# A graph-network block on one core: last z products interleaved with their sums, VectorE held until the last scatter is issued, x tiles 8 to 11 turned earlier

## The diff under test

Four things move; what is computed stays the same. (1) TensorE's last z products were done for all four tiles, feature chunk by feature chunk, and then the four sums; now the last two chunks are ordered so that tile 3 is complete first, and its sum comes before the last products of tiles 1 and 0. ScalarE and VectorE split the z tiles in that order, and copy out the first sum between them. (2) VectorE's subtractions for x tiles 4 to 7 and for W4 wait for a semaphore that GpSimd raises behind the issue of its last scatter; GpSimd's first node-stage additions wait for W4's low parts. (3) SyncE loads x tiles 8 to 11 before the wait on the last scatter, and three loads of x for the residual go behind the table rows; VectorE turns tiles 8 to 11 at the end of the edge stage instead of between the first blocks. (4) `w4_product(3)` now stands ahead of `w3_block(8)` on TensorE, and ScalarE rounds tiles 8 and 9 after block 3.

```diff
--- before.py
+++ after.py
@@ -262,6 +262,7 @@
     distance_last = nc.alloc_semaphore("distance_last")
     moved_last = nc.alloc_semaphore("moved_last")
     add_row_ready = nc.alloc_semaphore("add_row_ready")
+    last_issued = nc.alloc_semaphore("last_issued")
     turned_node = nc.alloc_semaphore("turned_node")
     xt_split_even = nc.alloc_semaphore("xt_split_even")
@@ -456,9 +457,8 @@
             sp.wait_ge(w_split, XC + 1 + 3 * KC)
             for k in range(RING):
                 load_again(0, 0, k)
-            sp.wait_ge(w_split, XC + 1 + 4 * KC)
-            for k in range(RING, 7):
-                load_again(0, 0, k)
+            for k in range(8, 12):
+                load_x(0, 0, k)
             sp.wait_ge(added, 16 * ET)
             for mb in range(KC):
                 cols = slice(mb * P, (mb + 1) * P)
@@ -466,7 +466,10 @@
                              pre[0:RING * P, cols].rearrange("(j p) d -> p j d", p=P)).then_inc(pre_in[mb], 16)
             for k in range(RING, 8):
                 load_pre(0, 0, k)
-            for k in range(8, 14):
+            sp.wait_ge(w_split, XC + 1 + 4 * KC)
+            for k in range(RING, 7):
+                load_again(0, 0, k)
+            for k in range(12, 14):
                 load_x(0, 0, k)
             for k in range(8, 10):
                 load_pre(0, 0, k)
@@ -691,9 +694,9 @@
             for i in range(GT):
                 add_last(i)
+            pool.memset(unread_i, 0).then_inc(last_issued, 1)
             pool.wait_ge(loaded_rows, 48)
-            pool.wait_ge(xt_split, RING)
-            pool.wait_ge(xt_split_even, RING)
+            pool.wait_ge(w_split, XC + 1 + 4 * KC)
             x_plus_b4(0, 0, 0)
             x_plus_b4(0, 0, 1)
             x_plus_beta(0, 0, 0)
@@ -942,20 +945,18 @@
                 w2_block(g, 2)
                 w2_block(g, 3)
-            def z_tiles_last():
+            def z_part_last(c, j):
                 g = NG - 1
-                for c in range(KC):
-                    pe.wait_ge(mish_split, NB * g + KC + c + 1)
-                    for j in reversed(range(GT)):
-                        if c == 0 and j >= 2:
-                            pe.wait_ge(vn_ready, NB * g + 2 * KC - j)
-                        elif c == 0:
-                            pe.wait_ge(agg_ready, GT * (g - 1) + 2 - j)
-                        mm = split_matmul(pe, ps[0:LE, z_bank(g, j), :], [m[:, c, j, 0:LE] for m in mt],
-                                          [w[:, c, :] for w in w3b], c == 0, c == KC - 1)
-                        if c == KC - 1:
-                            mm.then_inc(z_done, 1)
+                pe.wait_ge(mish_split, NB * g + KC + c + 1)
+                if c == 0 and j >= 2:
+                    pe.wait_ge(vn_ready, NB * g + 2 * KC - j)
+                elif c == 0:
+                    pe.wait_ge(agg_ready, GT * (g - 1) + 2 - j)
+                mm = split_matmul(pe, ps[0:LE, z_bank(g, j), :], [m[:, c, j, 0:LE] for m in mt],
+                                  [w[:, c, :] for w in w3b], c == 0, c == KC - 1)
+                if c == KC - 1:
+                    mm.then_inc(z_done, 1)
             def sum_tile_last(i):
@@ -971,8 +972,18 @@
             def last_rows():
-                z_tiles_last()
-                for i in range(GT):
+                for c in range(KC - 2):
+                    for j in reversed(range(GT)):
+                        z_part_last(c, j)
+                for j in (3, 2, 1):
+                    z_part_last(KC - 2, j)
+                z_part_last(KC - 1, 3)
+                z_part_last(KC - 2, 0)
+                z_part_last(KC - 1, 2)
+                sum_tile_last(0)
+                z_part_last(KC - 1, 1)
+                z_part_last(KC - 1, 0)
+                for i in range(1, GT):
                     sum_tile_last(i)
                 w3_block(0, 0, 0)
                 w3_block(0, 0, 1)
@@ -1041,9 +1052,11 @@
             for k in range(RING, 2 * RING):
                 w3_block(0, 0, k)
                 turn_pre(0, 0, k)
-            for k in range(RING - 1):
+            for k in range(RING):
                 w4_product(0, 0, k)
-            run_steps(pe, step, 4, TAIL_STEP)
+            w3_block(0, 0, UNROLL)
+            turn_pre(0, 0, UNROLL)
+            run_steps(pe, step, RING + 1, TAIL_STEP)
             w3_block(0, 0, BLOCKS - 2)
             turn_pre(0, 0, BLOCKS - 2)
             w3_block(0, 0, BLOCKS - 1)
@@ -1214,9 +1227,11 @@
             def last_rows():
                 w3a_hi(2)
                 w3a_hi(3)
-                for i in range(GT):
-                    z_hi_last(i)
+                z_hi_last(0)
+                z_hi_last(1)
                 agg_out_last(0)
+                z_hi_last(2)
+                z_hi_last(3)
                 agg_out_last(1)
                 act.wait_ge(loaded_w4, 16)
                 w4_hi(0)
@@ -1341,11 +1356,15 @@
             act.wait_ge(sum_done, GT * NG)
             first_block(0)
             first_block(1)
+            first_block(2)
+            first_block(3)
             xt_hi(0, 0, 8)
-            first_block(2)
+            ut_hi(0, 0, 3)
+            block_exp(0, 0, 4)
+            block_square(0, 0, 4)
+            block_ln(0, 0, 4)
+            block_inverse(0, 0, 4)
             xt_hi(0, 0, 9)
-            first_block(3)
-            first_block(4)
             first_block(5)
             run_steps(act, step, 2, TAIL_STEP)
             block_exp(0, 0, 78)
@@ -1593,14 +1612,19 @@
             def last_rows():
                 for c in range(KC):
                     weight_lo(XC + 1 + 2 * KC + c, w3a[1][:, c, :], w34_in[:, c, :], w3a[0][:, c, :])
-                for i in range(GT):
+                    if c == KC - 2:
+                        z_lo_last(0)
+                for i in range(1, GT):
                     z_lo_last(i)
                 for k in range(RING, 2 * RING):
                     turn_x(0, 0, k)
+                dve.wait_ge(last_issued, 1)
+                for k in range(RING, 2 * RING):
+                    xt_lo(0, 0, k)
                 for c in range(KC):
                     weight_lo(XC + 1 + 3 * KC + c, w4[1][:, c, :], w34_in[:, KC + c, :], w4[0][:, c, :])
-                for k in range(RING, 2 * RING):
-                    xt_lo(0, 0, k)
+                for k in range(2 * RING, 3 * RING):
+                    turn_x(0, 0, k)
             def w1_lo(c):
                 weight_lo(1 + c, w1[1][:, c, :], w1_in[:, c, :], w1[0][:, c, :])
@@ -1808,20 +1832,16 @@
             ut_lo(0, 0, 0)
             block_u(0, 0, 1)
             block_held(0, 0, 3)
-            turn_x(0, 0, 8)
-            turn_x(0, 0, 9)
-            xt_lo(0, 0, 8)
             ut_lo(0, 0, 1)
             block_u(0, 0, 2)
             block_held(0, 0, 4)
-            turn_x(0, 0, 10)
-            xt_lo(0, 0, 9)
             ut_lo(0, 0, 2)
             block_u(0, 0, 3)
             block_held(0, 0, 5)
             ut_lo(0, 0, 3)
+            xt_lo(0, 0, 8)
             block_u(0, 0, 4)
-            turn_x(0, 0, 11)
+            xt_lo(0, 0, 9)
             run_steps(dve, step, 2, TAIL_STEP)
             residual(0, 0, 72)
             block_held(0, 0, 78)
```

## The computation

```python
mish = lambda x: x * tanh(softplus(x))
h = mish(concat([x[src], x[dst], edge_attr]) @ W1 + b1)     # 5,000 edges
messages = mish(h @ W2 + b2)
agg = segment_sum(messages, dst, num_segments=10000)
u = mish(concat([x, agg]) @ W3 + b3)                        # 10,000 nodes
y = x + u @ W4 + b4
y = layernorm(y) * gamma + beta
out = layernorm(x + y)
```

## The kernel as it stood

| what | value |
|---|---|
| median of 3 runs | 1036.88 us |
| the profiled execution: its own time, its span | 1038.66 us, 1036.7 us |
| TensorE matmul busy | 1005.4 us (97%) |
| VectorE, ScalarE, GpSimd busy | 811.3, 695.1, 553.2 us (78, 67, 53%) |
| granted TensorE clock from 550.0 to 559.7 us | 1.00 |
| granted TensorE clock from 559.7 to 564.6 us | 0.65 |
| granted TensorE clock from 564.6 to 610 us | 1.00 |
| one `w3_block` and `turn_pre` and `w4_product` in the steady node stage | 5.92 us |

### Profiler output for the unedited kernel

How to read it: one execution, slowest core, us unless ns; L and a number is a source line. 1 busy time by engine, 2 the same in 40 slices (tenths; PEclk the granted TensorE clock), 3 DMA queues, 4 the chain that set the end, 5 groups by cost and what they waited for, 6 DMA issues and landing times. The chain is left out here.

```text
span 1036.7 us, 17056 instructions
## 1 busy us (share of the span) xinstructions
PE 1005.4 (97%) x4753; PEld 829.7 (80%) x4753; DVE 811.3 (78%) x1518; ACT 695.1 (67%) x1230; POOL 553.2 (53%) x757
## 2 busy tenths in 40 slices
PE   8999999999999999999998899999999999999996
PEld 6788878888888888888876688888888888888875
DVE  4786577677767776777884899999999999999866
ACT  3655455555555555555574888888888888888866
POOL 5321234151414141401027388888888888888866
PEclk9999999999999999999999999999999999999998
DMA  7799934151505151507148466555655555565412
GB/s 226 201 360 360 315 60 102 19 112 20 112 19 113 21 112 19 112 17 153 25 95 196 138 178 183 178 177 174 185 174 178 179 180 179 174 184 167 130 56 83
DMA packets 110422, 146.86 MB, mean 142 GB/s; under 512 B 12895, under 2 KB 56193, under 8 KB 110257
## 3 DMA queue, kind: packets, MB, share of 16 engines
q1 hardware_dynamic: 98222, 114.93, 35.8%
q0 software_dynamic: 12160, 31.46, 14.7%
HBM read 93.61 MB, written 52.74 MB: 141 GB/s over the span
## 5 line engine op out<-in xcount | busy, mean ns | idle before, releaser
L536 POOL DMA_INDIRECT pre_table<-agg,add_now x36 | 60.6, 1684 | 221.4 <-PE ps L777 104.1
L312 PE MATMUL ps<-w_hi,ut_hi 128*128 128x512 f32 x316 | 130.6, 413 | 1.8 <-DVE ut_lo L1671 1.8
L312 PE MATMUL ps<-xt_hi,w3a_hi 128*128 128x512 f32 (+1 forms) x320 | 123.8, 387 | 5.2 <-DVE xt_lo L1650 2.7
L312 PE MATMUL ps<-ft_hi,w_hi 128*128 128x500 f32 x320 | 124.3, 388 | 0.6 <-DVE ft_lo L1446 0.6
L314 PE MATMUL ps<-w_hi,ut_lo 128*128 128x512 f32 x316 | 124.2, 393 | 0.0
L314 PE MATMUL ps<-ft_hi,w_lo 128*128 128x500 f32 x320 | 123.9, 387 | 0.0
L313 PE MATMUL ps<-ft_lo,w_hi 128*128 128x500 f32 x320 | 123.9, 387 | 0.0
L313 PE MATMUL ps<-w_lo,ut_hi 128*128 128x512 f32 x316 | 123.7, 392 | 0.0
L314 PE MATMUL ps<-xt_hi,w3a_lo 128*128 128x512 f32 (+1 forms) x320 | 123.6, 386 | 0.0
L313 PE MATMUL ps<-xt_lo,w3a_hi 128*128 128x512 f32 (+1 forms) x320 | 123.2, 385 | 0.0
L606 POOL TENSOR_TENSOR y_row<-x_again,b_row 128x512 f32<-128x512 f32 (+1 forms) x79 | 114.4, 1457 | 5.7
(11 more groups left out here) (148 smaller groups left out, 2736.1 us busy)
## 6 DMA issues: line engine op xcount, KB each, us to landing
pre_table<-b_row SPq DMA_DIRECT2D x20, 1024.0 KB, 5.5
x_block<-in_x SPq DMA_DIRECT2D x312, 64.0 KB, 2.1
x_again<-in_x SPq DMA_DIRECT2D x78, 256.0 KB, 2.7
pre_row<-pre_table SPq DMA_DIRECT2D x78, 256.0 KB, 2.8
out_rows<-o_row SPq DMA_DIRECT2D x78, 256.0 KB, 2.6
w_in<-in_L_gnn_W SPq DMA_DIRECT2D x4, 1024.0 KB, 7.5
dst_row<-dst_rows SPq DMA_DIRECT2D x9, 244.1 KB
ea_all<-in_edge_attr SPq DMA_DIRECT2D x1, 1125.0 KB
```

The source lines that it names most:

```text
L312: pe.matmul(out_, lhs[0], rhs[0], start=first, stop=False)
L536: pool.indirect_dma_start(out=pre, out_offset=bass.IndirectOffsetOnAxis(ap=add_now[:, j:j + 1], axis=0), in_=agg[:, j, :], in_offset=None, ...
```

## Forecast, written ahead of the run

The prediction took TensorE to bound the kernel, at 97% of the span, so only its losses between the stages could be won: 1036.9 - 5.5 + 1.0 = 1032.4 us, with a range of 1029.3 to 1035.6 us.

## Timing with the edit

About level: a run takes 0.33% less time than it did.

| | before | after |
|---|---|---|
| median, in the same comparison | 1037.57 us (1033.95 to 1038.57, 10 runs) | 1033.42 us (1030.48 to 1037.42, 10 runs) |
| ratio | | 0.9967, 95% interval 0.9951 to 0.9982 |
| the profiled execution, its span | 1038.66, 1036.7 us | 1031.72, 1029.8 us |
| TensorE matmul busy | 1005.4 us | 1002.2 us |

The account below looks back on a forecast made before the run.

Parts of the forecast that it names:

- An earlier landing: Between the stages: the last scatter lands 1.8 us earlier, with the first sum ready about 1.1 us earlier and shorter issues.
- VectorE quiet: At the last scatters: with VectorE quiet, issues should fall from 2.0 or 2.1 us towards the 1.56 us of the first.
- A clock loss of 1.7 us that goes: Behind TensorE's first wait for table rows: clock of 0.65 for 4.9 us costs about 1.7 us; afterwards it probably holds.
- Block 3, which the first W4 product needs, met with 1 us of waiting: Early node stage: block 3 ready some 3 us sooner after the table rows; TensorE waits about 1 us for it.
- TensorE 5.5 us ahead at block 8, of which 1.0 comes back: Node stage: TensorE about 5.5 us ahead at block 8; about 1 us returns as later waits or in the tail.
- the payback: After block 8: VectorE's lag behind TensorE some 3 us longer, about 1 us returning as waits later or in the tail.
- The strongest way to the other side: Passage between stages: x loads for tiles 8 to 11 delay landing 3 us, held subtractions delay first blocks; about 1038.5 us.

## Review

### Why the prediction was right, and where its terms were off

The time fell as predicted: 1032.4 us was forecast, 1033.42 measured, and the range of 1029.3 to 1035.6 holds it. The main cause is this: from the landing of the last scatter on, VectorE and ScalarE's chain through the first blocks decides when the node stage gets under way, and the change brought its end, VectorE's first addition of x to a W4 product (the first residual), 3.9 us forward, counted from the last z products (those of the messages with W3's lower half). 2.1 us of it is an earlier landing, and 1.8 us the turns (VectorE's transposes) of x tiles 8 to 11 that left the chain. The same 3.9 us stand at blocks 12 and 79, the last, of the node stage.

The distances in the eight traces show that chain. From TensorE's first transposes of table rows to the first residual pass 22.33 us in the kernel before and in the changed kernel with the turns put back; 20.55 us pass in the kernel after and also with VectorE's wait for the last scatter's issue taken away, with the old order of z products and sums, or with `w4_product(3)` put back. The two runs in which VectorE's subtractions changed places have 22.78 and 24.21. From the first residual to the transposes of block 8 pass 10.64 to 10.67 us in all but the one with `w4_product(3)` put back, where the clock fell inside block 8 (12.11 us).

- **An earlier landing, predicted at 1.8 us: right, at 2.1.** The four issues of GpSimd's last scatters, of 1.56 to 2.10 us, became four of 1.56, which gives 1.3 us, and the first starts 0.8 us earlier, because its sum is ready sooner. With the z products and sums put back in the old order the issues kept 1.56 us, and the last ended 0.8 us later.
- **"VectorE quiet" as the reason for shorter issues: right in the main, but not by the hold.** The hold is VectorE's wait for the last issue. With it taken away the issues still took 1.56 us and block 12 came no later (82.19 us for 82.74, from the last z products). The x tiles' subtractions now precede W4's and wait for ScalarE anyway. With only these two groups swapped in the kernel before, the second and third issue fell from 2.00 and 1.88 to 1.56 us. With the two swapped back in the kernel after and no hold, of two issues that met subtractions one took 2.02 us and the other 1.56; why, stays open.
- **A clock loss of 1.7 us that goes: mis-sized.** From the first table rows to the end of block 4's W3 product TensorE needed 6.95 us before, at a clock of 0.65 for 4.9 us, and 5.89 us after, at 1.00. That is 1.1 us. The rows arrive one by one, some 0.9 us apart, so the slower transposes partly hid in waits. The chain felt none of it: its 22.33 us are the same in the kernel before and with the turns put back, where the clock stayed at 1.00. With the subtractions swapped in the kernel before it was 22.78, behind a clock of 0.60 over 7.2 us.
- **Block 3, which the first W4 product needs, met with 1 us of waiting: wrong, there is none.** Its subtraction was ready 15.3 us after the first transposes of table rows, but the rows came one by one and TensorE reached that product only after 15.9 us.
- **TensorE 5.5 us ahead at block 8, of which 1.0 comes back: both too small.** Its transposes of block 8 were 3.9 us earlier with 2.8 us of products (`w4_product(3)`) already done ahead of it, 6.7 us. Then it waited 0.3 us for VectorE's second residual addition (`w_row`) and 1.8 us for x tile 15, and lost some 0.3 us besides at each of the two; at block 12 it was 4.0 us ahead: 2.8 us came back. The step that failed is the size given to the payback. The forecast saw that VectorE lagged by 3 us more, but took the lag for something that would be mostly carried along; in fact TensorE could keep nothing beyond the vector chain's own advance. With `w4_product(3)` put back behind block 8 the three waits of TensorE (1.3, 0.3 and 1.8 us) became one of 3.5 us, the first residual stayed, and block 12 came 1.3 us later, no more than the 1.5 us that the clock, 0.63 behind that wait, cost in block 8.

The two errors nearly cancel: 5.5 less 1.0 was forecast, 6.7 less 2.8 happened. That the number came so close is in this part luck. The strongest way to the other side, x loads that delay the scatters by 3 us and held subtractions that push the first blocks back, hardly showed: SyncE asked for the table rows 5.4 us after the last issue's end, 5.2 us in the kernel before, and without the hold the first residual came 0.5 us earlier. What the kernel's time shows is the whole change alone, at 0.33%; the parts are read from one trace each.

### What to carry to other kernels

Before counting a filled wait as gain, find the chain that the engine will wait for next: here 2.8 us of products moved into TensorE's gap came back as waits four blocks later, and only what shortened the VectorE and ScalarE chain stayed. Keep VectorE operations with two operands in SBUF away from GpSimd's work, its additions as well as its scatter issues; here the order of two groups of subtractions did that, with the additions waiting for the second group, and the hold behind the last issue was not needed. Where executions differ by more than the effect, count both traces from a point ahead of the change and compare marks behind it.

### What the runs showed of the hardware

- VectorE's two-operand subtractions beside GpSimd's two-operand additions can be nearly stopped: four took 11.19 us in place of 2.50, and one of these 7.23 in place of 0.68, while the additions beside them took up to 1.7 us each in place of 1.3. The scatter issues lose less, 1.88 to 2.10 us for 1.56 in five of the six issues of the last scatters that began beside such subtractions, and nothing in the sixth.
- The clock fell to its lower level (1.2 of 2.4 GHz) for part of a stretch behind short waits, but not each time. With the turns put back the stretch of 4.4 us behind a wait of 1.85 us had 0.63; behind 1.82 us in the kernel after it stayed at 1.00. Behind the tail's wait of 2.6 us it was 0.66 over 5.0 us in the kernel before and 1.00 in the kernel after. The falls in the kernel before and with the turns or `w4_product(3)` put back cost 1.1 to 1.7 us each. With the hold taken away it was 0.50 for 5.0 us in the tail, and from the start of block 79 to the end passed 2.9 us more than in the kernel after (31.1 for 28.2). A few such falls would make up much of the 7 to 8 us by which executions of one kernel differ, which was not tested.
